# New slot tables for a selective scan, with a table of its own for the Y products

## The edit

Every slot table of every engine is made anew (the tables name the slot of a step; the order of the steps on one queue stays, except where the new slots turn it around). The Y products of step T are no longer issued in slot T+1 for all T: a table gives each of the 32 steps of a unit a lead in half slots, from -1 (at the end of slot T) to -5 (at the end of slot T+2). Before, the lead was -2 for all. DT products and exponentials get tables as well, with the leads that they had (6, 4, 5, 3). A ring for exponentials that leave PSUM is added, with an empty list of steps that use it (EVICTED). In unit 0 the SyncE queue loads the rows of steps 0 to 3, waits until the first half's dt rows have landed, and then loads the rows of steps 4 to 7 and 8 to 15; before, it loaded 4 to 15 at once and without this wait.

```diff
-PE_LATE = {"xm0": 2, "xm1": 4, "z0": 7, "z1": 7, "dt0": 8, "dt1": 8, "bt": 9, "bc": 10, "xt": 12}
+PE_LATE = {"xm0": 1, "xm1": 3, "z0": 4, "z1": 8, "dt0": 9, "dt1": 9, "bt": 9, "bc": 10, "xt": 13}
...
-ACT_LATE = {"xnT": 1, "xm": 7, "cv0": 7, "silu": 8, "dtx": 9, "na": 10, "e": 10, "bc": 12, "xt": 13, "hi_xb": 14,
-            "ln": 15, "mid_xb": 19, "hi_dt": 23, "mid_dt": 24}
+ACT_LATE = {"xnT": 0, "xm": 5, "cv0": 6, "silu": 9, "dtx": 10, "na": 10, "e": 11, "bc": 13, "xt": 14, "hi_xb": 15,
+            "ln": 15, "mid_xb": 17, "hi_dt": 19, "mid_dt": 22}
...
-DVE_LATE = {"carry": 0, "cv1": 8, "cv2": 8, "cv3": 8, "wl": 17, "dt": 20}
-DVE_BACK = {"gate": 1, "h1": 9, "hn": 10, "columns": 13, "sm": 15, "qm": 28, "out": 31}
+DVE_LATE = {"carry": 3, "cv1": 9, "cv2": 9, "cv3": 9, "wl": 16, "dt": 18}
+DVE_BACK = {"gate": 0, "h1": 10, "hn": 11, "columns": 12, "sm": 13, "qm": 24, "out": 30}
...
-POOL_LATE = {"w": 16, "r1_xb0": 16, "r1_xb1": 19, "cl0": 19, "cl1": 20, "lo_xb0": 23, "lo_xb1": 24, "r1_dt": 24,
-             "lo_dt": 25}
+POOL_LATE = {"w": 16, "r1_xb0": 17, "r1_xb1": 17, "cl0": 17, "cl1": 18, "lo_xb0": 19, "lo_xb1": 19, "r1_dt": 20,
+             "lo_dt": 23}
...
-SP_LATE = {"hi": 12, "mid": 12, "lo": 12, "hi_dt": 16, "mid_dt": 16, "lo_dt": 20, "rows0": 21, "decay0": 21,
-           "decay1": 21}
-SP_NEXT = {"rows1": 7}
+SP_LATE = {"hi": 21, "mid": 24, "lo": 25, "hi_dt": 25, "mid_dt": 25, "lo_dt": 25, "rows0": 25, "decay0": 28,
+           "decay1": 30}
+SP_NEXT = {"rows1": 0}
...
-AHEAD = 2
+PE_DT0 = [6, 6, ...]          # 32 entries, all 6;  PE_DT1: all 4;  ACT_A0: all 5;  ACT_A1: all 3
+PE_Y = [-1, -1, -1, -2, -3, -2, -5, -4, -2, -3, -2, -1, -1, -1, -1, -1, -5, -3, -1, -3, -5, -3, -1, -2, -2, -4, -4,
+        -4, -3, -1, -1, -1]
+EVICTED = []
+def due(leads, now):
+    return [T for T in range(max(now // 2 - 4, 0), min(now // 2 + 9, SEQ)) if 2 * T - leads[T % TU] == now]
...
# SyncE, unit 0
-            load_rows(0)(0, first=True, q1=FIRST_Q, loaded=first_rows)
-            load_rows(0)(0, first=True, q0=FIRST_Q)
+            load_rows(0)(0, first=True, q1=FIRST_Q, loaded=first_rows[0])
+            sp.wait_ge(decay_rows[0][0], 16 * NB * PARTS)
+            load_rows(0)(0, first=True, q0=FIRST_Q, q1=2 * FIRST_Q, loaded=first_rows[1])
+            load_rows(0)(0, first=True, q0=2 * FIRST_Q)
             load_decay(1)(0, first=True)
             load_rows(1)(0, first=True)
...
# TensorE
+            def scan_products(now):
+                for T in due(PE_Y, now):
+                    scan_y(*divmod(T, TU))
+                for T in due(PE_DT1, now):
+                    scan_dt(T, 1)
+                for T in due(PE_DT0, now):
+                    scan_dt(T, 0)
...
                 for t in range(TU):
                     scan_u(m * TU + t + 1)
-                    if t:
-                        scan_y(m, t - 1)
-                    elif m:
-                        scan_y(m - 1, TU - 1)
-                    scan_dt(m * TU + t + AHEAD, 1)
-                    scan_dt(m * TU + t + AHEAD + 1, 0)
+                    scan_products(2 * (m * TU + t))
                     if m:
                         for step in BACK.get(t, []):
                             step(m - 1)
...
+                    scan_products(2 * (m * TU + t) + 1)
```

More of the change, by code:

```diff
@@ L46 @@
 A_RING, U_RING = 4, 2
-AHEAD = 2
+E_RING = 4
 LORA_ROWS = 4 * S
@@ L73 @@
 }
-PE_EARLY = {"embT": 23, "h0": 24, "xnT": 31}
-PE_LATE = {"xm0": 2, "xm1": 4, "z0": 7, "z1": 7, "dt0": 8, "dt1": 8, "bt": 9, "bc": 10, "xt": 12}
[L83 to L87, removed]
@@ L95 @@
-DVE_BACK = {"gate": 1, "h1": 9, "hn": 10, "columns": 13, "sm": 15, "qm": 28, "out": 31}
-DVE_HALF = {"gate": 17, "h1": 26, "hn": 30, "sm": 31}
-POOL_EARLY = {"gather": 11, "rs1": 30, "hres0": 30, "hres1": 30, "rs2": 30}
-POOL_LATE = {"w": 16, "r1_xb0": 16, "r1_xb1": 19, "cl0": 19, "cl1": 20, "lo_xb0": 23, "lo_xb1": 24, "r1_dt": 24,
-             "lo_dt": 25}
-POOL_BACK = {"rs": 10, "permute": 11}
-POOL_FILL = {"cs1": 5, "cs2": 12, "cs3": 22, "cs0": 27}
-POOL_HALF = {"rs": 28}
-SP_LATE = {"hi": 12, "mid": 12, "lo": 12, "hi_dt": 16, "mid_dt": 16, "lo_dt": 20, "rows0": 21, "decay0": 21,
-           "decay1": 21}
@@ L105 @@
-SP_NEXT = {"rows1": 7}
-LORA_SLOT = 12
+SP_LATE = {"hi": 21, "mid": 24, "lo": 25, "hi_dt": 25, "mid_dt": 25, "lo_dt": 25, "rows0": 25, "decay0": 28,
+           "decay1": 30}
+SP_NEXT = {"rows1": 0}
+POOL_EARLY = {"gather": 1, "rs1": 26, "hres0": 27, "hres1": 29, "rs2": 29}
+POOL_LATE = {"w": 16, "r1_xb0": 17, "r1_xb1": 17, "cl0": 17, "cl1": 18, "lo_xb0": 19, "lo_xb1": 19, "r1_dt": 20,
+             "lo_dt": 23}
+POOL_BACK = {"rs": 11, "permute": 12}
+POOL_FILL = {"cs1": 8, "cs2": 13, "cs3": 23, "cs0": 31}
@@ new lines @@
+POOL_HALF = {"rs": 26}
+ACT_EARLY = {"embT": 20, "h0": 24}
+ACT_LATE = {"xnT": 0, "xm": 5, "cv0": 6, "silu": 9, "dtx": 10, "na": 10, "e": 11, "bc": 13, "xt": 14, "hi_xb": 15,
+            "ln": 15, "mid_xb": 17, "hi_dt": 19, "mid_dt": 22}
+ACT_BACK = {"store": 0, "yT": 3, "hnT": 12, "hid0": 17, "hid1": 17, "hid2": 18, "hid3": 20, "hid4": 20, "hid5": 21,
+            "hid6": 22, "hid7": 23, "gelu": 23}
+ACT_HALF = {"yT": 22, "hnT": 31}
+DVE_EARLY = {"st1": 25, "xa": 26, "st2": 27, "xn": 29}
+DVE_LATE = {"carry": 3, "cv1": 9, "cv2": 9, "cv3": 9, "wl": 16, "dt": 18}
@@ new lines @@
+DVE_BACK = {"gate": 0, "h1": 10, "hn": 11, "columns": 12, "sm": 13, "qm": 24, "out": 30}
+DVE_HALF = {"gate": 18, "h1": 25, "hn": 29, "sm": 31}
+PE_EARLY = {"embT": 14, "h0": 22, "xnT": 30}
+PE_LATE = {"xm0": 1, "xm1": 3, "z0": 4, "z1": 8, "dt0": 9, "dt1": 9, "bt": 9, "bc": 10, "xt": 13}
+PE_BACK = {"yT": 2, "wo0": 6, "wo1": 7, "hnT": 11, "s": 12, "hid0": 15, "hid1": 16, "hid2": 17, "hid3": 17,
+           "hid4": 19, "hid5": 20, "hid6": 21, "hid7": 22, "q": 23, "out1a": 23, "out1b": 24, "out1c": 24,
+           "out1d": 25, "out0a": 26, "out0b": 26, "out0c": 27, "out0d": 28}
@@ new lines @@
+PE_HALF = {"yT": 18, "wo": 22, "hnT": 29, "s": 30}
+LORA_SLOT = 12
+PE_DT0 = [6, 6, 6, 6, 6, 6, 6, 6, 6, 6, 6, 6, 6, 6, 6, 6, 6, 6, 6, 6, 6, 6, 6, 6, 6, 6, 6, 6, 6, 6, 6, 6]
+PE_DT1 = [4, 4, 4, 4, 4, 4, 4, 4, 4, 4, 4, 4, 4, 4, 4, 4, 4, 4, 4, 4, 4, 4, 4, 4, 4, 4, 4, 4, 4, 4, 4, 4]
+PE_Y = [-1, -1, -1, -2, -3, -2, -5, -4, -2, -3, -2, -1, -1, -1, -1, -1, -5, -3, -1, -3, -5, -3, -1, -2, -2, -4, -4,
+        -4, -3, -1, -1, -1]
+ACT_A0 = [5, 5, 5, 5, 5, 5, 5, 5, 5, 5, 5, 5, 5, 5, 5, 5, 5, 5, 5, 5, 5, 5, 5, 5, 5, 5, 5, 5, 5, 5, 5, 5]
@@ L109, with all_due @@
+ACT_A1 = [3, 3, 3, 3, 3, 3, 3, 3, 3, 3, 3, 3, 3, 3, 3, 3, 3, 3, 3, 3, 3, 3, 3, 3, 3, 3, 3, 3, 3, 3, 3, 3]
+EVICTED = []
+EARLIEST = -16
 TAIL = {"yT": 1, "wo": 3, "hnT": 6, "s": 7}
+def due(leads, now):
+    return [T for T in range(max(now // 2 - 4, 0), min(now // 2 + 9, SEQ)) if 2 * T - leads[T % TU] == now]
+def all_due(leads):
+    assert sorted(T for now in range(EARLIEST, 2 * SEQ + 8) for T in due(leads, now)) == list(range(SEQ))
 def by_slot(slots, steps):
@@ L187, in build @@
         AR = sb("AR", [128, A_RING, PH * D])
+        ER = sb("ER", [128, E_RING, PH * D])
         HR = sb("HR", [128, H_RING, HALVES, PH * D])
@@ L231, in build @@
         dts_written = [[sem(f"dts_written_{par}_{h}") for h in range(T2)] for par in ("even", "odd")]
-        first_rows = sem("first_rows")
+        first_rows = [sem(f"first_rows_{i}") for i in range(2)]
         rl_loaded = [sem(f"rl_loaded_{h}") for h in range(T2)]
@@ L298, in dt_bank, with evicted, decay @@
             return DT[T % len(DT)]
+        def evicted(T):
+            return T % TU in EVICTED
+        def decay(T):
+            return ER[:, T % E_RING] if evicted(T) else dt_bank(T)[:, :]
         def u_bank(T, e):
@@ L393, in build @@
                         (B2P[:], b2), (SCL[:], row(scale, SCL))]
+        for leads in (PE_DT0, PE_DT1, PE_Y, ACT_A0, ACT_A1):
+            all_due(leads)
         block = ctx.enter_context(nc.Block())
@@ L897, in exp_pool @@
             def exp_pool(T):
-                if T >= SEQ:
+                if T == 0:
                     return
@@ L904, in exp_pool, with exp_second @@
                 f(AR[:, T % A_RING], dt_bank(T)[:, :], ACT.Exp, scale=ACOL[:, 0:1]).then_inc(a_ready[0], 1)
-            def exp_in_place(T):
-                if T >= SEQ:
+            def exp_second(T):
+                if T == 0:
                     return
                 act.wait_ge(dt_ready[1], T)
-                f(dt_bank(T)[:, :], dt_bank(T)[:, :], ACT.Exp, scale=ACOL[:, 0:1]).then_inc(a_ready[1], 1)
+                if evicted(T) and T > E_RING:
+                    act.wait_ge(v_done, T - E_RING)
+                f(decay(T), dt_bank(T)[:, :], ACT.Exp, scale=ACOL[:, 0:1]).then_inc(a_ready[1], 1)
             for t in range(TU):
@@ L949, in _, with exps @@
             act.wait_ge(back_loaded, 16 * len(BACK_WEIGHTS))
[L950 to L953, removed]
+            def exps(now):
+                for T in due(ACT_A1, now):
+                    exp_second(T)
```

(26 more changed lines are left out.)

## The program it belongs to

```python
h = tok_emb_table[x] @ tok_proj_w.T                 # 64 sequences x 256 steps x 256 channels
residual = layernorm(h)
x_main, z = split((layernorm(residual) * g + b) @ W_in.T)
x_conv = silu(causal_conv(x_main, 4 taps) + conv_b)
dt = softplus(x_conv @ W_dt.T + b_dt); Bm = x_conv @ W_B.T; Cm = x_conv @ W_C.T
for t in range(256):                                # state: 256 channels x 64
    state = exp(A * dt[t]) * state + x_conv[t] * Bm[t]
    y[t] = state @ Cm[t] + x_conv[t] * Dp
h = h + (y * silu(z)) @ W_out.T + residual
lt = layernorm(h)[:, 1:17]                           # m1, m2: products of these 16 tokens
hid = gelu(layernorm(h) @ W1.T + scale * low_rank(m1) + b1)
out = h + hid @ W2.T + scale * low_rank(m2) + b2
```

## Baseline

| what | number |
|---|---|
| median of three runs | 823.41 us (822.78 to 827.39) |
| the profiled execution: time, span of its slowest core | 827.42 us, 825.6 us |
| spans of the eight cores | 813.8 to 825.6 us |
| busy share TensorE, VectorE, ScalarE, GpSimd | 88%, 75%, 61%, 59% |
| mean granted TensorE clock, core 0 (1 is full speed) | 0.934 |
| TensorE busy and clock, 0 to 70 us | 22.16 us, 0.79 |
| TensorE busy and clock, 115 to 230 us | 98.35 us, 0.88 |
| TensorE's waits for loads of DTR, in all | 19.9 us in 4, longest 9.5 us |
| TensorE's waits for VectorE's HR (U products) | 12.7 us in 43 |
| loads of DTR, issue to landing, 40 to 125 us | 3.5 least, 7.3 median, 10.4 most, us |

### Its profile

How to read it: one execution, slowest core, us unless ns; L and a number is a source line. 1 busy time by engine, 2 the same in 40 slices (tenths; PEclk the granted TensorE clock), 3 DMA queues, 4 the chain that set the end, 5 groups by cost and what they waited for, 6 DMA issues and landing times. The chain is left out here.

```text
span 825.6 us, 15497 instructions; the slowest of 8 cores (813.8 to 825.6 us)
## 1 busy us (share of the span) xinstructions
PE 724.0 (88%) x5138; PEld 366.4 (44%) x5138; DVE 618.1 (75%) x1323; ACT 500.8 (61%) x833; POOL 485.7 (59%) x682
## 2 busy tenths in 40 slices
PE   1716989598999999999989998999999999989898
PEld 0502422154544543554554554454454554325467
DVE  2144888698769986899778987898679975798641
ACT  1423766376664877478656877487837866456632
POOL 4153578456856586557766686558746675565420
PEclk9956978699989999999999999999989998989899
DMA  6173014510163014411243024401342116300000
GB/s 171 56 152 59 4 30 95 74 16 22 44 111 54 7 30 99 66 33 33 65 76 57 4 59 95 60 14 33 92 62 44 30 32 109 56 2 1 1 13 14
DMA packets 62119, 42.83 MB, mean 52 GB/s; under 512 B 25832, under 2 KB 57744, under 8 KB 60704
## 3 DMA queue, kind: packets, MB, share of 16 engines
q1 hardware_dynamic: 58312, 36.54, 23.5%
q10 hardware_dynamic: 3216, 4.79, 2.0%
q0 software_dynamic: 512, 0.53, 0.3%
HBM read 22.37 MB, written 19.40 MB: 51 GB/s over the span
## 5 line engine op out<-in xcount | busy, mean ns | idle before, releaser
L664 POOL TENSOR_TENSOR V<-AR,HR 128x256 f32<-128x256 f32 x510 | 368.0, 743 | 241.4 <-DVE HR L1153 217.0
L726 ACT ACTIVATE DT<-DT,ACOL 128x512 f32<-128x512 f32 x255 | 168.2, 660 | 214.7 <-PE DT L1427 213.3
L1153 DVE TENSOR_TENSOR HR<-V,U 128x256 f32<-128x256 f32 x512 | 193.1, 415 | 60.8 <-PE U L1409 39.9
L1146 DVE TENSOR_TENSOR V<-DT,HR 128x512 f32<-128x512 f32 x255 | 175.7, 689 | 70.7 <-ACT DT L726 61.7
L1427 PE MATMUL DT<-DTR,SEL 128*128 128x512 bf16 x510 | 167.3, 402 | 31.8 <-DMA DTR<-rows_x 19.9
L726 ACT ACTIVATE AR<-DT,ACOL 128x512 f32<-128x512 f32 x255 | 173.3, 680 | 22.2 <-PE DT L1427 21.9
L1158 DVE TENSOR_TENSOR HR<-V,U 128x512 f32<-128x512 f32 x256 | 174.3, 681 | 0.0
L1447 PE MATMUL Y<-HR,CS 128*32 128x256 f32 x2048 | 171.6, 408 | 0.0
L1409 PE MATMUL U<-RM,LS 18*128 18x256 bf16 x1024 | 136.9, 282 | 16.7 <-DVE HR L1153 6.9
L1427 PEld LDWEIGHTS DT<-DTR,SEL 128*128 128x128 bf16 x510 | 33.5, 98 | 154.5 <-issue 78.9
L1409 PEld LDWEIGHTS U<-RM,LS 18*128 18x128 bf16 x1024 | 39.4, 93 | 132.5 <-issue 54.0
(11 more groups left out here) (143 smaller groups left out, 749.7 us busy)
## 6 DMA issues: line engine op xcount, KB each, us to landing
RM<-rows_x SPq DMA_DIRECT2D x60, 144.0 KB
LS<-rows_b SPq DMA_DIRECT2D x60, 72.0 KB
rows_x<-HI SPq DMA_DIRECT2D x16, 192.0 KB, 2.3
rows_x<-MID SPq DMA_DIRECT2D x16, 192.0 KB, 2.3
rows_x<-LO SPq DMA_DIRECT2D x16, 192.0 KB, 2.3
DTR<-rows_x SPq DMA_DIRECT2D x90, 32.0 KB, 7.0
W<-in_w ACTq DMA_DIRECT2D x2, 1024.0 KB, 7.7
rows_b<-HI SPq DMA_DIRECT2D x16, 96.0 KB, 2.2
```

The source lines that it names most:

```text
L664: tt(V[:, 0, cols], AR[:, T % A_RING, cols], HR[:, (t - 1) % H_RING, 0, cols], ALU.mult).then_inc(v_pool_done, 1)
L726: return nc.scalar.activation(dst, src, func, **kw)
L1146: tt(V[:, 1], dt_bank(T)[:, :], HR[:, (t - 1) % H_RING, 1], ALU.mult).then_inc(v_done, 1)
L1153: tt(HR[:, t % H_RING, 0, cols], V[:, 0, cols], u_bank(T, 0)[:, cols], ALU.add).then_inc(h_pool_done if g == 0 else h_done, 1)
```

## Forecast, written ahead of the run

The prediction took TensorE to set the pace mid-kernel, so only its idle time could be won. From 823.4 us it took 6 (first wait), 5 (second wait) and 3 (Y's table), giving 809 us, range 798 to 822.

## Measured

Change in run time: -3.3%.

The changed kernel takes 796.64 us (median of 6 runs, 795.99 to 798.46) against 824.35 us of the kernel before in the same series (822.78 to 827.39): a ratio of 0.967, 95% interval 0.9655 to 0.9684.

The account below looks back on a forecast made before the run.

Parts of the forecast that it names:

- The direction: Whole kernel: the change makes it faster, chance 0.80 (same 0.12, slower 0.08).
- the two long waits for dt rows: TensorE idles 9.27 us at the start and 9.54 us in unit 0; 6 and 5 us were to go.
- the largest term: Units other than unit 0: some 5% idle in small pieces; Y's table moving products off crowded slots wins 3 us.
- Y's table: Y products' leads: moving products away from crowded slots was put at 3 us.
- The premise that only idle time can be won: Middle of the kernel: TensorE sets the pace and the change takes no work from it, so only idle time counts.
- The strongest way to the other side: 13 of 32 Y products ahead of U products cost 0.2 us each in eight units, 21 us: about 833; slower 0.08.
- The first wait: Kernel start: holding back the rows of steps 4 to 15 starts the scan near 62 us, 6 us earlier.
- The second wait: Unit 0, TensorE's 9.54 us wait for the next unit's dt rows: loads start some 5 us earlier, saving 5 us.

## Looking back

### Why the prediction was wrong

The direction was seen rightly, and so were the two long waits for dt rows, of which one paid; the time fell by 27.7 us where 14 were forecast, because the largest term had been put down at 3 us. (A unit is 32 scan steps, and slot t is the place of a unit's step t in each engine's list.)

**The main cause is the end of each unit.** In the kernel before, slot 29 had VectorE's two norms of a later unit one behind the other, with a wait of 1.08 us for GpSimd between, while TensorE worked off four of the eight pieces of the feed-forward output product from slot 28. Core 5, unit 4, from the last addition of step 29 to that of step 30:

```profile
505.62 0.68 DVE L1158 TENSOR_TENSOR HR<-V,U 128x512 f32<-128x512 f32 x1
...
505.81 1.89 PE L1378 MATMUL BA<-W,HH 128*128 128x256 f32 x8
506.22 0.74 DVE L1001 BATCH_NORM_STATS2 ST<-H 128x6 f32<-128x256 f32 x2
...
508.40 1.89 PE L1378 MATMUL BA<-W,HH 128*128 128x256 f32 x8
508.64 0.73 DVE L1015 TENSOR_SCALAR XA<-H,MV,RS 128x256 f32<-128x256 f32 x2 [1.08 <-POOL RS L536]
509.41 0.75 DVE L1001 BATCH_NORM_STATS2 ST<-XA 128x6 f32<-128x256 f32 x2
...
510.80 0.68 DVE L1146 TENSOR_TENSOR V<-DT,HR 128x512 f32<-128x512 f32 x1
...
512.06 0.68 DVE L1158 TENSOR_TENSOR HR<-V,U 128x512 f32<-128x512 f32 x1
```

The two hid behind each other, but the scan stood for 6.4 us in that step (5.75 in units 6 and 7, which have the pieces but no norms there), while the two ahead of it took 2.3 us each. The same step in the changed kernel takes 3.15 us:

```profile
497.82 0.68 DVE L1204 TENSOR_TENSOR HR<-V,U 128x512 f32<-128x512 f32 x1
...
498.00 1.03 PE L1424 MATMUL BA<-W,HH 128*128 128x256 f32 x4
...
498.41 1.38 DVE L1061 TENSOR_SCALAR XA<-XA,MV,RS 128x256 f32<-128x256 f32 x2
...
499.71 0.68 DVE L1192 TENSOR_TENSOR V<-DT,HR 128x512 f32<-128x512 f32 x1
...
500.97 0.67 DVE L1204 TENSOR_TENSOR HR<-V,U 128x512 f32<-128x512 f32 x1
```

The change spreads the norms over slots 25 to 29 and the pieces over 23 to 28, so that VectorE's extra steps run beside TensorE's extra pieces: steps 23 to 31 take 28.0 us in a unit at full clock (before: 30.6), and the other 23 steps 59.9 (before: 59.0). With the norms and the pieces put back where they were, and all else new, the kernel took 820.3 us instead of 796.6: 23.7 of the 27.7 us, and its units at full clock took 89.7 us (before: 89.8; changed: 87.7). The parts of the change don't add, as the Y products below show, and the new end alone was not tried on the old kernel.

**The step that failed: "the other units hold some 5% idle in many small pieces ... I put 3 us on that".** Units 1 to 7 became 18.9 us shorter. The idle pieces were counted on TensorE and taken to be small and scattered, and only Y's table had a price: the new slots of VectorE's norms and of the output pieces had no term of their own. The place where the time gathers, one 6.4 us step at the end of a unit, shows only when the time from scan step to scan step is laid out, slot by slot. About 2 us per unit come without any help of the clock (units 3 and 4, at full clock in both kernels: 89.8 to 87.7 us), some 14 us in seven units. The remaining 5 or so go with the clock: the time at half speed in units 1 to 7 fell from 42.9 to 17.1 us (medians of the cores' sums). This split is an estimate from units 3 and 4. The premise that only idle time can be won, as the change takes no work from TensorE, held for half of it: in unit 4 TensorE's idle time fell from 5.0 to 3.9 us and its busy time from 84.9 to 83.8, as the Y products, in larger groups, took 19.4 us for 20.5.

**The Y products: right that their table matters, wrong in kind.** It was counted as a small gain of its own. By itself it is none: with the new Y table (but for its first entry) on the old slots the kernel took 857.1 us, and with the new slots and the old Y order 842.7, both slower than the 824.4 of before. The new slots move the gate of the finished unit to slot 0. Unless the last Y product of that unit is moved ahead of it, VectorE waits 1.08 us for it, TensorE then waits 1.09 us for VectorE, and the granted clock is 0.53 in the 6.6 us behind that. Four entries at the unit's edge put back, nothing else, made it 824.6 us.

**The strongest way to the other side** was that 13 Y products ahead of the next U products would each cost 0.2 us, 21 in all. Four of these 13 are the entries just named; putting them back costs 27.9 us. The price that it named shows in one place: in unit 0 a group of three Y products ahead of a U product goes with a step of 5.8 us, where it took 3.0 with the group spread; the group ran at half clock there, in 2.79 us.

**The first wait: right in size, only partly in means.** 6 us were forecast; the first step fell by 6.8 (10.9 to 4.1 us). But with the new wait on SyncE's queue taken out and the rows of steps 4 to 15 issued at once, the kernel took 798.6 us, only 2.0 more, and the first step 5.9 us. That run still had these rows in two smaller sets of loads; its first dt loads landed after 4.2 us at most on core 0, against 10.4 before. The forecast blamed the loads of these rows, which the old trace does have beside the dt loads, issued from 53.57 us on. But there the same queue also issues the dt rows of steps 16 to 31 from 56.99 us, when none of the six first dt loads had landed; with the rows in two sets it did so from 57.61 us, when five had. Neither was undone in a run of its own, so which of them held the dt loads up stays open.

**The second wait: right that it goes, wrong that time goes with it.** TensorE's wait of 9.54 us for unit 1's dt rows disappeared, as the loads started at 123.92 us instead of 142.43. The forecast took 5 us from it; steps 16 to 32 took 46.6 us before and 46.8 after. Two things took its place, and no run separates them fully. The old trace has VectorE and GpSimd busy inside that wait: the norms of a later unit ran from 145.24 to 152.88 us, hidden by it. Now they stand in slots 25 to 29, and in unit 0 steps 25, 26, 27 and 29 take 3.0 to 3.4 us each, where the shortest take 2.05. And the clock: of these sixteen steps 34.1 us are at half clock, against 21.0 before. Part of that hangs on three Y products gathered for a gelu that unit 0 doesn't have: with these spread out again steps 16 to 32 took 43.9 us, 20.5 of them at half clock.

On TensorE's granted clock: it fell from 1.00 to a mean of 0.53 behind a wait of TensorE of 1.09 us in one run, and to 0.64 behind one of 3.10 us in another, but stayed at 1.00 behind one of 1.56 us in the changed kernel; at the lower level the same matmuls took 2.08 us instead of 1.05. The Trainium skill's page "TensorE: Matmul & The Clock Gate" (section "What's actually happening") states that the array stands at 1.2 GHz by default and activity raises it to 2.4; the two levels in these runs, one half of the other, agree.

### What to carry to other kernels

Where an in-order schedule pairs engines slot by slot, lay out the time from step to step and look for the slots well above the floor: two long chains of different engines in one slot may hide behind each other, and moving one of them alone can be worse than leaving both (here 825.1 us with only the output pieces moved and 837.2 with only the norms moved, against 820.3 with both in the old place and 796.6 with both spread). Before counting a wait as a gain, list what the other engines do inside it, and look at the clock of the stretch when it is gone. And when a schedule is remade as a whole, test its halves: here each half alone was slower than the kernel that it improved.

### What was not expected of the hardware

With the four Y entries put back, 6.6 us at a granted clock of 0.53 stood behind a wait of 1.09 us on TensorE, in each of units 2 to 6, and the change of order cost 27.9 us, far more than the waits themselves. That it isn't the length of the wait alone shows in the changed kernel, where one of 1.56 us is followed by 6.6 us at 1.00.

Y products share a start when they stand together: 8 matmuls took 0.64 us, 16 took 1.07 and 24 took 1.50, so each further group of 8 costs 0.43 us. The Trainium skill's page "TensorEngine Tiling (Array Packing)" (section "Key Properties") says that changing the tiling mode drains TensorE; the 0.21 us saved per joined group would fit it, as the Y products are the 128x32 ones among others of full width. This was not tried by itself.
